# A two-layer graph attention kernel: another order of two products, weight sums on GpSimd, bias mixing in other slots, and idle matmuls at both ends

## Chip, cores and metric

One core of one Trainium2 chip runs the whole program. The metric is the device time of one execution in microseconds (us).

## What is computed

Two layers over 128 batches of 64 nodes with 512 features (8192 tokens), 16 heads of 32. Each layer is attention among the 64 nodes of a batch under an adjacency mask, a projection, a residual and a layer norm:

```python
qkv = (x @ Wqkv + bqkv).reshape(b, n, 3, h, dh)
scores = einsum('bhnd,bhmd->bhnm', q, k) / sqrt(dh)
attn = softmax(where(adj + eye > 0, scores, -inf))
y = einsum('bhnm,bhmd->bhnd', attn, v) @ Wproj + bproj
x = layernorm(x + y)
```

## The kernel before

**Tiling.** Tokens come in groups of 512 (16 groups a layer, 32 stages in all). A stage k has four slots p = 0 to 3, written (k, p); a slot handles one pair of batches (128 tokens, number 4k + p) and computes one quarter of q and k of group k + 1. Every engine walks the slots in a loop of its own; semaphores tie the loops together, and the order within each loop is written out by hand. All fp32 products are split in a high and a low part (`x_hi`, `x_lo`, `wqk_hi`, `wqk_lo`), so one product is three matmuls per half of the contraction.

**The products.** The first two groups of a layer compute q and k plainly (`plain_product`, L587). All later groups use a scheme of seven products of 128x256 blocks, `A11, A12, S2, S3, S1, S4, A22` (L558), which need sums of blocks of the weights (`S...`) and of x (`T...`). `A11`, `S2`, `S1`, `S4` add up in one PSUM bank (the chain bank); ScalarE saves it after each (`save_chain`, L896), and the next of them waits for that. `A12` goes to the side bank (bank 3, which is also the bank of the projection), and waits until VectorE has added the last projection to the residual (`residual`, L1118). `S3` and `A22` go to the difference bank; `A22` waits for VectorE's `add_diff(r, 1)` (L1077).

**TensorE's slot** is: scores (L646), `A11, A12, S2, S3`, half of the values (L614), the transposes of the last pair's probabilities (L659), `S1`, the other half of the values, attend (L676), `S4`, `A22`, and the projection of the last pair (L700, then L705).

**VectorE's slot** is: mask (L1084), row maximum (L1090), subtract (L1092), `add_side` (L1069), `normalise` of the pair two back (L1130), the low parts of weights where a slot in the table `LATE` came just before (`split_pair`, four of L1047), `add_diff` (L1077), row sum (L1098), reciprocal, `split_y` (L1109), scale (L1105), `add_diff`, weight sums where the tables say so (`sum_pair`, L1143 to L1152), transposes of x (L1035, slots 0 and 1), bias mixing (L1160, L1163) and `residual` (L1118, L1121, L1124).

**GpSimd's slot** is: `add_bias` (L1278), in slot 2 the four sums of x (`sum_x`, L1317), in slot 3 the low parts of x (L1323), `inverse_deviation` of the last pair (L1285, L1287), which waits for the end of VectorE's `residual`, and then the weight sums of table `SUMS` (`sum_pair`, four operations, L1300 to L1309).

**Weights.** ScalarE makes the high parts of the summed weights at the end of a slot of `LATE` (L818), as soon as the sums are there, and VectorE makes the low parts in the next slot. In layer 0 the sums of the weight pairs 2 and 3 are VectorE's, at the end of the slots (0, 2) and (0, 3). In layer 1 they are GpSimd's, in (17, 0) and (17, 1). The projection's bias is mixed with the value bias by VectorE in (1, 3) and (2, 0) and multiplied on TensorE in `MIX_SLOT` (2, 1), L712.

**Ends.** TensorE's first matmul waits for x and the first weights. At the end the last pair has no other work beside it: transposes, attend, projection, residual, norm, store follow one another.

Of the kernel before, what the change touches and what calls it, by code (L numbers as in the profile page):

```python
# [12 lines left out]
P = 128  # L13
NODES = 64
E = 512
# [5 lines left out]
STAGES = TOKENS // GROUP  # L21
# [6 lines left out]
ALL_PAIRS = 2 * LAYER_PAIRS  # L28
LAST = 2 * STAGES - 1
RING = 5  # L30

EPS = 1e-5
MASKED = -3.0e38
# [30 lines left out]
def x_order(group):  # L64

    if group == 0:
        return B11, B12, B21, B22
    if group == 1:
        return B11, B12, B21, B22
    if plain(group):  # L70
        return (B11, B21, B12, B22) if plain(group - 1) else (B11, B21, B22, B12)
    if plain(group - 1):

        return T2, T3, T1, T4, B11, B21, B12, B22
    return B11, B21, T2, T3, T1, B22, T4, B12


X_COUNT = {}
# [26 lines left out]
def summed_groups(group):  # L105
# [5 lines left out]
LATE_V = {(STAGES - 1, 0): (0, 1)}  # L111


LATE = {(0, 0): (0, 0, SUMMED), (0, 1): (0, 1, SUMMED), (0, 2): (0, 2, SUMMED), (1, 0): (0, 3, SUMMED),
        (STAGES - 2, 0): (1, 0, PLAIN), (STAGES - 2, 1): (1, 1, PLAIN),
        (STAGES - 1, 1): (1, 2, PLAIN),
        (STAGES, 2): (1, 0, SUMMED), (STAGES, 3): (1, 1, SUMMED),
# [2 lines left out]
LAST_PLAIN = (STAGES - 1, 1), (1, 3, PLAIN)  # L120


SUMS = {(STAGES + 1, 0): (1, 2), (STAGES + 1, 1): (1, 3)}
DVE_SUMS_LAST = {(0, 2): (0, 2), (0, 3): (0, 3), (STAGES, 2): (1, 0)}
DVE_SUMS_WITHIN = {(STAGES, 3): (1, 1)}

MIX_SLOT = (2, 1)


def transposed(k, p):  # L130
# [17 lines left out]
def build(nc, x, adj, weights, out):  # L148
    ctx = ExitStack()
    with ctx:  # L150
# [210 lines left out]
        def _(sp):  # L361
# [79 lines left out]
            def stage(k):  # L441
                n, layer = PAIRS * k, int(k >= STAGES)
                for p in range(PAIRS):

                    if k == 0 and p >= 2:

                        sp.wait_ge(w_lo_done, w_count(0, p - 2, S4))
                        load_pair(0, p)
                    if (k, p) == (1, 2):

                        sp.wait_ge(w_lo_done, w_count(0, 3, S4))
                        sp.dma_start(w_raw[:], proj_rows(1)).then_inc(mixed_raw_loaded, 16)
# [67 lines left out]
        def _(pe):  # L520
# [191 lines left out]
                nc.tensor.matmul(bank, ones[:], proj_raw(layer)[:, 0, :], start=True, stop=True).then_inc(bias_mixed, 1)  # L712

            pe.wait_ge(consts_done, 6)
            for half in range(2):
                for v in range(PAIRS):
                    values(v, half)
# [8 lines left out]
            def slot(k, p):  # L726
# [10 lines left out]
                elif plain(k + 1):  # L737
                    plain_product(r, 0, 0)
                    plain_product(r, 0, 1)
                    if within:  # L740
                        plain_product(r, 1, 0)
                        if pair > 0:
                            transpose_probs(pair - 1, k)
                        values(group + within[0], 0)
                        if pair > 0:
                            attend(pair - 1, k)
                        plain_product(r, 1, 1)
                        values(group + within[0], 1)
                    else:
                        plain_product(r, 1, 0, (0,))  # L750
                        transpose_probs(pair - 1, k)
                        plain_product(r, 1, 0, (1,))
                        plain_product(r, 1, 1, (0,))
                        attend(pair - 1, k)
                        plain_product(r, 1, 1, (1,))
                elif within:
                    for e in (A11, A12, S2, S3):
                        product(r, e)
                    values(group + within[0], 0)
                    transpose_probs(pair - 1, k)  # L760
                    if (k, p) == MIX_SLOT:

                        pe.wait_ge(side_done, chained(r) + 1)
                        mix_bias(1, acc[:, 3, :])
                    product(r, S1)
                    values(group + within[0], 1)
                    attend(pair - 1, k)
                    product(r, S4)
                    product(r, A22)
                else:  # L770
                    for e in (A11, A12, S2, S3):
                        product(r, e)
                    transpose_probs(pair - 1, k)
                    product(r, S1)
                    attend(pair - 1, k)
                    product(r, S4)
                    product(r, A22)
# [6 lines left out]
            for k in range(2 * STAGES):  # L784
                for p in range(PAIRS):
                    slot(k, p)

            transpose_probs(ALL_PAIRS - 1, LAST + 1)
            attend(ALL_PAIRS - 1, LAST + 1)
            project(ALL_PAIRS - 1)  # L790


        @block.scalar
        def _(act):
# [157 lines left out]
            def slot(k, p):  # L952
# [16 lines left out]
                if seven:  # L969
                    save_chain(r, 0)  # L970
                    split_next(p == 3, B11)
                    save_chain(r, 1)
                    split_next(p == 3, B21, T2)
                for half in LATE_V.get((k, p), ()):
                    split_v(1, half)
                if pair > 0:
# [8 lines left out]
                if pair > 0:  # L985
                    split_y(pair - 1, k)
                if seven:
                    split_next(p == 3, T3)
                    save_chain(r, 3)
                    split_next(p == 3, T1)  # L990
                if eight:
# [26 lines left out]
        def _(dve):  # L1018
# [182 lines left out]
            def slot(k, p):  # L1201
# [39 lines left out]
                    split_pair(*LATE[k, p])  # L1241
                if transposed(k, p):
                    transpose_x(k + 2, transposed(k, p))
                if (k, p) in ((1, 3), (2, 0)):
                    dve.wait_ge(mixed_raw_loaded, 16)
                    mix_bias(1, (0, 1) if k == 1 else (2, 3))
                if pair > 0:
                    residual(pair - 1)

# [10 lines left out]
        def _(pool):  # L1260
# [69 lines left out]
            def slot(k, p):  # L1330
# [5 lines left out]
                if k < LAST - 1:  # L1336
# [3 lines left out]
                        split_x(k + 2, ahead)  # L1340
                    if p == 3:
                        split_x(k + 2, x_order(k + 2)[len(ahead):])
                if pair > 0:
                    inverse_deviation(pair - 1)
                if (k, p) in SUMS:
                    sum_pair(*SUMS[k, p])

            for k in range(2 * STAGES):
                for p in range(PAIRS):
# [32 lines left out]
```

## Time and profile before

| what | value |
|---|---|
| three runs, us | 1812.9, 1813.85, 1815.21 (median 1813.85) |
| the profiled execution, us | 1814.64, span 1812.8 |
| TensorE matmuls busy | 1765.6 us (97%) |
| VectorE / ScalarE / GpSimd busy | 1517.4 / 887.9 / 825.8 us |
| mean granted TensorE clock | 0.993 |
| TensorE idle before L558, behind ScalarE's save (L896) | 10.8 us, 2 times |
| TensorE idle before L558, behind VectorE's residual (L1118) | 5.3 us, 3 times |

The span is what the engines' instructions cover; the execution's own time is 1.8 us longer. A busy share near 100% says that an engine has always something in its queue, not that it runs at its best. The granted clock is a share of full speed (2.4 GHz); 0.5 is 1.2 GHz.

### The profile page before, as it was taken

Reading aid. Unit: us, or ns where it says so; the run is one execution under the profiler, and the core shown is the slowest. Engines: PE = TensorE matmul, PEld = TensorE weight load, DVE = VectorE, ACT = ScalarE, POOL = GpSimd, SP = SyncE. Lnnn points to the kernel's source line nnn. Section 1 sums busy time; section 2 is a strip of 40 time slices with the busy share of each in tenths; the row PEclk is TensorE's granted clock in tenths of the full one; section 3 lists DMA queues with packets and bytes.
Section 4 is the critical chain, followed back from the end, with each engine's and each line's share of the span. In section 5 each row is a group of like instructions: output and inputs, shape, how many; then the busy total and the mean of one; then the engine's idle time right before and its main releaser. Section 6 shows DMA issues by size and latency. Waiting matters only on the chain.

```text
span 1812.8 us, 58307 instructions
## 1 busy us (share of the span) xinstructions
PE 1765.6 (97%) x25572; PEld 1500.2 (83%) x25572; DVE 1517.4 (84%) x1981; ACT 887.9 (49%) x1689; POOL 825.8 (46%) x760
## 2 busy tenths in 40 slices
PE   7989999999999999999999799999999999999996
PEld 5778888888888888888778688888888888888885
DVE  5788888888888888888868788888888888888887
ACT  5544444455444455445445344544544544554532
POOL 2435544455544455543325345544445544545511
PEclk9999999999999999999999899999999999999999
DMA  9132222222122222123323122212222212222111
GB/s 221 37 83 60 62 64 65 60 67 65 36 67 66 60 66 65 35 66 92 94 71 95 48 60 60 66 37 65 67 65 60 64 38 66 66 66 60 43 49 42
DMA packets 124524, 118.63 MB, mean 65 GB/s; under 512 B 8816, under 2 KB 88688, under 8 KB 124272
## 3 DMA queue, kind: packets, MB, share of 16 engines
q1 hardware_dynamic: 123632, 113.85, 25.3%
q8 instruction: 203, 3.33, 0.8%
q10 hardware_dynamic: 640, 1.05, 0.3%
q14 instruction: 49, 0.40, 0.1%
HBM read 81.31 MB, written 33.55 MB: 63 GB/s over the span
## 4 chain that ended last, share of the span: by engine, by line
PE 94%; DVE 3%; issue 1%; ACT 1%; POOL 1%; DMA 0%; SPq 0%; POOLq 0%; DVEq 0%; ACTq 0%
PE acc L558 34%; PE acc L614 19%; PE acc L700 13%; PE acc L705 6%; PE att L659 6%; PE att L646 6%; PE att L676 5%; PE acc L587 5%; PE att L614 1%; ACT probsT L915 0%; DMA x_in<-in_x 0%; DVE probs L1105 0%; DVE x_res L1118 0%; DVE stats L1121 0%; DVE row_max L1090 0%
## 5 line engine op out<-in xcount | busy, mean ns | idle before, releaser
L558 PE MATMUL acc<-x_hi,wqk_hi 128*128 128x256 f32 x1568 | 486.4, 310 | 16.1 <-ACT partial L896 10.8
L558 PE MATMUL acc<-x_lo,wqk_hi 128*128 128x256 f32 x1568 | 443.7, 283 | 0.0
L558 PE MATMUL acc<-x_hi,wqk_lo 128*128 128x256 f32 x1568 | 442.4, 282 | 0.0
L1285 POOL TENSOR_TENSOR var_eps<-mean_var,epsilon 128x1 f32<-128x1 f32 x128 | 24.7, 193 | 863.6 <-DVE mean_var L1124 863.6
L896 ACT ACTIVATE partial<-acc,bias_qkv 128x256 f32<-128x256 f32 x336 | 159.0, 473 | 420.7 <-PE acc L558 420.7
L558 PEld LDWEIGHTS acc<-x_hi,wqk_hi 128*128 128x128 f32 x1568 | 297.1, 190 | 43.0 <-issue 17.2
L558 PEld LDWEIGHTS acc<-x_lo,wqk_hi 128*128 128x128 f32 x1568 | 298.1, 190 | 0.2 <-issue 0.2
L558 PEld LDWEIGHTS acc<-x_hi,wqk_lo 128*128 128x128 f32 x1568 | 296.6, 189 | 0.0
L915 ACT ACTIVATE probsT<-att 128x1024 f32<-128x1024 f32 x123 | 126.5, 1029 | 311.3 <-PE att L659 311.3
L1092 DVE TENSOR_TENSOR probs<-probs,row_max 128x1024 f32<-128x1024 f32 x128 | 204.7, 1599 | 4.4
L1098 DVE TENSOR_REDUCE row_sum<-probs 128x16 f32<-128x1024 f32 x128 | 156.1, 1219 | 61.9 <-ACT probs L921 61.6
L700 PE MATMUL acc<-wvp_hi,yT_hi 128*128 128x512 f32 x512 | 203.3, 397 | 1.4 <-ACT yT_hi L926 1.4
L700 PE MATMUL acc<-wvp_lo,yT_hi 128*128 128x512 f32 x512 | 203.1, 397 | 0.0
L1323 POOL TENSOR_TENSOR x_lo<-x_in,x_hi 128x512 fp32r<-128x512 f32 x112 | 175.2, 1577 | 55.8 <-ACT x_hi L871 55.8
L614 PE MATMUL acc<-wvp_hi,x_hi 128*128 128x512 f32 x496 | 198.1, 399 | 0.0
L614 PE MATMUL acc<-wvp_hi,x_lo 128*128 128x512 f32 x496 | 196.5, 396 | 0.0
L1323 POOL TENSOR_TENSOR x_lo<-xT,x_hi 128x512 fp32r<-128x512 f32 x124 | 188.5, 1533 | 16.8 <-ACT x_hi L871 16.8
L614 PE MATMUL acc<-wvp_lo,x_hi 128*128 128x512 f32 x496 | 195.7, 395 | 0.0
L910 ACT ACTIVATE v_rows<-acc 64x256 f32<-64x256 f32 x496 | 187.0, 377 | 14.8 <-PE acc L614 10.6
L1105 DVE TENSOR_TENSOR probs<-probs,row_inv 128x1024 f32<-128x1024 f32 x128 | 180.0, 1406 | 0.3
L1278 POOL TENSOR_TENSOR x_res<-x_res,bias_out 128x512 f32<-128x512 f32 x128 | 166.9, 1304 | 0.0
L1090 DVE TENSOR_REDUCE row_max<-probs 128x16 f32<-128x1024 f32 x128 | 156.2, 1221 | 4.4
(101 smaller groups left out, 3293.4 us busy)
## 6 DMA issues: line engine op xcount, KB each, us to landing
x_res<-in_x SPq DMA_DIRECT2D x64, 256.0 KB, 2.7
hidden<-x_res SPq DMA_DIRECT2D x64, 256.0 KB, 2.1
x_in<-hidden SPq DMA_DIRECT2D x64, 256.0 KB, 4.9
x_res<-hidden SPq DMA_DIRECT2D x64, 256.0 KB, 2.7
out<-x_res SPq DMA_DIRECT2D x64, 256.0 KB, 2.1
x_in<-in_x SPq DMA_DIRECT2D x60, 256.0 KB, 5.3
w_raw<-in_L_gnn_Wqkv SPq DMA_DIRECT2D x96, 64.0 KB, 2.0
w_raw<-in_L_gnn_Wqkv SPq DMA_DIRECT2D x16, 128.0 KB, 6.3
```

The costliest lines, as they stand in the source:

```text
L558: last = nc.tensor.matmul(bank, w[:, e, kk, P * j:P * (j + 1)], xs[:, e, kk, :], start=(e in (A11, A12, S3) and kk == 0 and i == 0), stop= ...
L614: last = nc.tensor.matmul(bank, xs[:, e, kk, P * (t % 2):P * (t % 2 + 1)], w[:, 2 * half + kk, 0:E], start=(half == 0 and kk == 0 and i == 0),
L700: nc.tensor.matmul(acc[:, 3, :], yT_hi[:, blk, :], w[:, blk, E:2 * E], start=(blk == 0 and i == 0), stop=False, skip_group_check=True)
L896: nc.scalar.activation(partial[:, step, :], chain_bank, ACT.Identity, bias=bias).then_inc(chain_saved, 1)
L910: last = nc.scalar.activation(dst, src, ACT.Copy)
L915: nc.scalar.activation(probsT[:].rearrange("t (b c) -> t b c", b=2), turned_banks(k), ACT.Copy).then_inc(probsT_saved, 1)
L1090: nc.vector.tensor_reduce(row_max[:], heads, AX_X, ALU.max).then_inc(max_done, 1)
L1092: nc.vector.tensor_tensor(heads, heads, by_head(row_max[:]), ALU.subtract).then_inc(shifted_done, 1)
L1098: nc.vector.tensor_reduce(row_sum[:], heads, AX_X, ALU.add).then_inc(sum_done, 1)
L1105: nc.vector.tensor_tensor(heads, heads, by_head(row_inv[:]), ALU.mult).then_inc(probs_done, 1)
L1278: nc.gpsimd.tensor_tensor(x_res[:, pair % 4, :], x_res[:, pair % 4, :], bias_out[:, pair // LAYER_PAIRS, :], ALU.add).then_inc(x_res_done, 1)
L1323: nc.gpsimd.tensor_tensor(x_lo[:, e], x_source(e), x_hi[:, e].bitcast(F32), ALU.subtract).then_inc(x_lo_done, 1)
```

## The change

In every summed group `S3` is issued third and `S2` fourth; the order of the x blocks follows (`T3` ahead of `T2`), and ScalarE makes `T3` together with `T2`. In layer 0 the sums of the weight pairs 2 and 3 go from VectorE to GpSimd, into the slots (1, 0) and (1, 1), and their high and low parts follow. GpSimd's weight sums stand ahead of `inverse_deviation`. The bias mixing goes from (1, 3), (2, 0) and (2, 1) to (2, 2), (2, 3) and (3, 2). TensorE runs 40 fp32 matmuls on the identity before its first work, and 5, 4 and 3 matmuls of 512 columns between the steps of the last pair.

```diff
+WARM_TURNS = 40
@@ x_order
-    return B11, B21, T2, T3, T1, B22, T4, B12
+    return B11, B21, T3, T2, T1, B22, T4, B12
@@
-LATE = {(0, 0): (0, 0, SUMMED), (0, 1): (0, 1, SUMMED), (0, 2): (0, 2, SUMMED), (1, 0): (0, 3, SUMMED),
+LATE = {(0, 0): (0, 0, SUMMED), (0, 1): (0, 1, SUMMED), (1, 0): (0, 2, SUMMED), (1, 1): (0, 3, SUMMED),
@@
-SUMS = {(STAGES + 1, 0): (1, 2), (STAGES + 1, 1): (1, 3)}
-DVE_SUMS_LAST = {(0, 2): (0, 2), (0, 3): (0, 3), (STAGES, 2): (1, 0)}
+SUMS = {(1, 0): (0, 2), (1, 1): (0, 3), (STAGES + 1, 0): (1, 2), (STAGES + 1, 1): (1, 3)}
+DVE_SUMS_LAST = {(STAGES, 2): (1, 0)}
-MIX_SLOT = (2, 1)
+MIX_SLOT = (3, 2)
@@ SyncE: second projection weights
-                    if (k, p) == (1, 2):
+                    if (k, p) == (1, 3):
@@ TensorE
             pe.wait_ge(consts_done, 6)
+            for _turn in range(WARM_TURNS):
+                nc.tensor.matmul(acc[:, 0, 0:P], ident[:], ident[:], start=True, stop=True)
@@
-                    for e in (A11, A12, S2, S3):
+                    for e in (A11, A12, S3, S2):
@@
+            def idle(count):
+                for _ in range(count):
+                    nc.tensor.matmul(acc[:, 2, :], x_hi[:, B11, 0, 0:P], wvp_hi[:, 0, 0:E], start=True, stop=True)
+            pe.wait_ge(v_saved, ALL_PAIRS)
+            idle(5)
             transpose_probs(ALL_PAIRS - 1, LAST + 1)
+            idle(4)
             attend(ALL_PAIRS - 1, LAST + 1)
+            idle(3)
             project(ALL_PAIRS - 1)
@@ ScalarE
-                    split_next(p == 3, B21, T2)
+                    split_next(p == 3, B21, T3, T2)
@@
-                    split_next(p == 3, T3)
@@ VectorE
-                if (k, p) in ((1, 3), (2, 0)):
+                if (k, p) in ((2, 2), (2, 3)):
-                    mix_bias(1, (0, 1) if k == 1 else (2, 3))
+                    mix_bias(1, (0, 1) if p == 2 else (2, 3))
@@ GpSimd
+                if (k, p) in SUMS:
+                    sum_pair(*SUMS[k, p])
                 if pair > 0:
                     inverse_deviation(pair - 1)
-                if (k, p) in SUMS:
-                    sum_pair(*SUMS[k, p])
```

## Rows read from the trace of the kernel before

**Rows 1.** The page: busy time by engine, and the chain that ended last.

```profile
PE 1765.6 (97%) x25572; PEld 1500.2 (83%) x25572; DVE 1517.4 (84%) x1981; ACT 887.9 (49%) x1689; POOL 825.8 (46%) x760
...
PE 94%; DVE 3%; issue 1%; ACT 1%; POOL 1%; DMA 0%; SPq 0%; POOLq 0%; DVEq 0%; ACTq 0%
```

**Rows 2.** Windows, one per slot: length, TensorE busy, granted clock, DMA share, GB/s.

```profile
72.78:87.25 14.47, 14.36 (x185) 1.00 0.13 41
87.25:103.01 15.76, 14.45 (x185) 1.00 0.19 58
103.01:122.54 19.53, 15.80 (x203) 0.83 0.44 89
163.56:178.61 15.05, 13.74 (x203) 1.00 0.58 123
178.61:193.96 15.35, 14.86 (x205) 1.00 0.21 61
738.66:752.26 13.60, 13.60 (x204) 1.00 0.14 42
901.61:915.71 14.10, 14.10 (x186) 1.00 0.37 128
...
989.27:1002.96 13.69, 13.69 (x204) 1.00 0.74 154
1002.96:1023.63 20.67, 15.25 (x204) 0.83 0.11 36
1023.63:1044.21 20.58, 15.16 (x204) 0.92 0.09 27
```

**Rows 3.** Timeline, slot (17, 1): GpSimd, ScalarE, TensorE (start, duration, instruction, idle before).

```profile
1005.68 0.72 POOL L1300 TENSOR_TENSOR w_sum<-w_raw 128x256 f32<-128x256 f32 x1
...
1006.43 0.42 ACT L818 ACTIVATE wqk_hi<-w_sum 128x256 fp32r<-128x256 f32 x1 [4.97 <-POOL w_sum L1300]
...
1010.91 0.55 PE L558 MATMUL acc<-x_hi,wqk_hi 128*128 128x256 f32 x1 [5.42 <-ACT partial L896]
```

**Rows 4.** Timeline, slots (0, 3) and (1, 0): VectorE's first sum, TensorE's stall.

```profile
102.07 1.51 DVE L1143 TENSOR_TENSOR w_sum<-w_raw 128x256 f32<-128x256 f32 x1
...
108.56 0.55 PE L558 MATMUL acc<-x_hi,wqk_hi 128*128 128x256 f32 x1 [3.73 <-DVE x_res L1118]
```

**Rows 5.** Timeline, slot (0, 2): VectorE's residual, subtract and splits; GpSimd's last x sum.

```profile
72.89 0.69 DVE L1118 TENSOR_TENSOR x_res<-acc,x_res 128x512 f32<-128x512 f32 x1 [1.59 <-PE acc L705]
...
77.04 2.10 DVE L1092 TENSOR_TENSOR probs<-probs,row_max 128x1024 f32<-128x1024 f32 x1
...
81.93 2.18 DVE L1047 TENSOR_TENSOR wqk_lo<-w_raw,wqk_hi 128x256 fp32r<-128x256 f32 x3
...
81.69 1.47 POOL L1317 TENSOR_TENSOR x_in<-xT,x_in 128x512 f32<-128x512 f32 x1
```

**Rows 6.** Timeline, slot (17, 0): first matmuls of A11 and A22, VectorE's add_diff.

```profile
990.11 0.39 PE L558 MATMUL acc<-x_hi,wqk_hi 128*128 128x256 f32 x1
...
999.35 0.29 PE L558 MATMUL acc<-x_hi,wqk_hi 128*128 128x256 f32 x1
...
997.44 0.41 DVE L1077 TENSOR_TENSOR qk<-acc,partial 128x256 f32<-128x256 f32 x1
```

**Rows 7.** Timeline, the program's start: first values, one at full clock, first plain product, bias matmul; VectorE's second x_lo.

```profile
11.56 0.77 PE L614 MATMUL att<-wvp_hi,x_hi 128*128 128x512 f32 x1 [11.56 <-DVE x_lo L1040]
...
17.66 0.40 PE L614 MATMUL att<-wvp_lo,x_hi 128*128 128x512 f32 x1
...
25.62 0.40 PE L587 MATMUL acc<-x_hi,wqk_hi 128*128 128x512 f32 x1
...
48.04 1.02 PE L712 MATMUL acc<-probs,ones 128*128 128x512 f32 x2
...
15.00 0.69 DVE L1040 TENSOR_TENSOR x_lo<-xT,x_hi 128x512 fp32r<-128x512 f32 x1 [0.69 <-ACT x_hi L871]
```

**Rows 8.** Windows, as in rows 2, the last projection.

```profile
1802.80:1806.20 3.40, 3.40 (x10) 0.50 0.14 50
```

## The prediction, on record before the result

> **What bounds the kernel now.** I read the page first: TensorE is busy 97% of the span, and it carries 94% of the chain that ended last [rows 1]. So only two things can move the time: gaps and slow stretches of TensorE, and what it is made to do in addition. Next I cut the span into slots, one window each, and compared them. An undisturbed summed slot takes 13.60 us, a plain one 14.10 [rows 2]. The reader is to see which windows are longer, and at which granted clock. There are four kinds.
>
> (a) Layer 0, slots (0, 2), (0, 3), (1, 0): 14.47, 15.76 and 19.53 us against 14.10, 14.10 and 13.60, so 0.37 + 1.66 + 5.93 = 7.96 us too long. The timeline says why: VectorE makes four weight sums at the end of (0, 3), its residual comes late, and A12 waits 3.73 us for it [rows 4]. The clock of that slot is 0.83 [rows 2]: TensorE restarts at 1.2 GHz.
>
> (b) Layer 1, slots (17, 1) and (17, 2): 20.67 and 20.58 us, 14.05 us too long. GpSimd begins its sums only at 1005.68, behind `inverse_deviation`, which waits for the residual; ScalarE has stood 4.97 us before the first high part, and S2 has waited 5.42 us for ScalarE's save, again with a cold restart [rows 3].
>
> (c) Slots (2, 0) and (2, 1): 15.05 and 15.35 us, 3.2 us too long together; here VectorE mixes the bias and TensorE multiplies it [rows 2].
>
> (d) 30 of the summed slots, above all the first of each stage, take 0.06 to 0.09 us more than 13.60, as (17, 0) does [rows 2]; the loss lies at S2, which waits for the save of A11.
>
> Outside the slots: the first values run at 0.43 us a matmul (14 from 11.56 to 17.66), then at 0.234 (34 from 17.66 to 25.62) [rows 7], and the last projection has 3.4 us at half clock [rows 8].
>
> **Sums off VectorE in layer 0.** Without them the slots (0, 3) and (1, 0) have what a plain and a summed slot have elsewhere. The 0.37 us of (0, 2) stays: it lies ahead of the sums. Gain 7.96 - 0.37 - 0.08 = 7.5 us, the idle 3.73 us and the cold restart among it.
>
> **What it costs.** The low parts of pairs 2 and 3 move to VectorE's slots (1, 1) and (1, 2), and there GpSimd works beside them. The critical wait is A22's, on `add_diff`. In (17, 0), with GpSimd quiet during the four splits, `add_diff` starts 997.44 - 989.27 = 8.17 us after the slot's start and ends at 8.58; A22 starts at 999.35, so 10.08 after it [rows 2, 6]. The margin is 1.5 us. In (0, 2), with GpSimd's four x sums beside VectorE, the splits end at 81.93 + 2.18 = 84.11, 11.33 us after the slot's start: `subtract` takes 2.10 us, and each split waits for an x sum of 1.47 us to end [rows 5]. The operations of the two engines take turns. So:
> - (1, 2) gets just this company (x sums and four splits): add_diff ends at 11.33 + 0.41 = 11.74, 1.66 us behind A22's place, and VectorE comes into the slot about 0.95 us late from (1, 1). Stall 2.7 us.
> - (1, 1): the four weight sums, 0.72 us each [rows 3] and 0.8 apart, meet subtract, normalise and two splits, together about 2.4 us more. Stall 0.4 at A22 and 0.15 at the next A12: 0.55 us.
> - (1, 0) has no splits: no loss.
> Sum 3.25 us; from below 0 (GpSimd finds gaps), from above 3.73 us, the longest VectorE stall of the trace [rows 4], for each of the two.
>
> The Trainium skill (SBUF — State Buffer, section "Who interferes with whom") speaks against this move: a VectorE operation with two SBUF inputs and a GpSimd operation that reads SBUF share a port pair under an exclusive lock, held for the whole instruction. The row of `subtract`, 2.10 us, agrees [rows 5]. By durations of operations without turns, the moved work would be free; by the rule it costs the stalls above.
>
> **Sums ahead of `inverse_deviation` in layer 1.** GpSimd can then begin on pair (1, 2) in (17, 0), right behind `add_bias`; its raw weights have long landed. For pair (1, 3) SyncE's load waits for splits in (17, 0) and lands some 3 us before GpSimd comes to it. ScalarE finds its sums ready, so the 14.05 us of waiting and cold restarts go. In their place, by the same turns:
> - (17, 0): all four splits meet a weight sum: add_diff ends 4 x 0.8 = 3.1 us or so later, at 11.7, against 10.08: 1.65 us, and 0.14 at A12.
> - (17, 1): as (1, 1), but with VectorE already 0.95 us behind: 1.1 + 0.1.
> - (17, 2): as (1, 2): 2.45.
> Sum 5.45 us, gain 14.05 - 5.45 = 8.6 us. From below: no gain at all if the sums still come late (then 14.05 stays); from above 14.05.
>
> **Cold clock.** The stalls of about 2.6 us in (1, 2) and (17, 2) lie between ones of the trace: 3.73 and 5.42 us were followed by half clock [rows 2 to 4], and small ones were not (0.37 and 1.66 us too long at clock 1.00) [rows 2]. A cold restart lasts about 3.4 us at half clock as in [rows 8], so about 1.5 us lost. I take it for one of the two: 1.5 us; bounds 0 and 3.
>
> **S3 ahead of S2.** S2 gets 0.7 us more for ScalarE's save, and the 30 small losses go: 30 x 0.08 = 2.4 us. S3's own wait (the last `add_diff`) lies ahead of the residual that A12 waits for anyway. S1 comes sooner after S2, but values (1.4 us) and transposes (0.8 us) lie between, and the save takes under 0.5. Bounds 0 and 2.7 (0.09 each).
>
> **Bias mixing.** In (2, 2) it fits VectorE's slack. In (2, 3) it meets GpSimd's low parts of x, as in (1, 3) before, so A12 of (3, 0) stalls by 1.2 where (2, 0) lost 1.45. The matmul takes its 1.02 us [rows 7] wherever it is, and waits a little longer in a slot with x sums. Altogether 2.9 for 3.2: gain 0.3; bounds -0.7 and 1.5. SyncE's loads behind it have slots of slack.
>
> **The start.** PE's 40 matmuls wait for GpSimd's constants at about 2.2 us. The bias matmul, fp32 with 512 columns, is two passes in 1.02 us at full clock [rows 7], so a pass of 128 columns is about 0.11 and 0.21 cold. Cold lasted 17.66 - 11.56 = 6.1 us last time [rows 7]; here the clock should rise near 7.5 us, after some 25 of the 80 passes, and the other 55 take 6 us: done at 13.4. That is 1.9 us behind the data, but then the 48 values take 48 x 0.234 = 11.2 us, and B12 (15.00 + 0.69 = 15.69) is in time for the 13th. End 24.7 against 25.62: gain 0.95. From below: all 80 passes cold, 17 us, done at 19.3, values until 30.5, a loss of 5; from above 14 x 0.2 = 2.7.
>
> **The end.** The idle matmuls (5, 4, 3 of 0.234 us) fit waits of 1.6, 1.2 and 0.7 us; only the last is tight (0.1 us). If they keep the clock up, the half-clock stretch of 3.4 us [rows 8] goes: gain 1.4; bounds -0.5 and 1.5.
>
> **Sum.** -7.5 + 3.25 - 8.6 + 1.5 - 2.4 - 0.3 - 0.95 - 1.4 = -16.4 us. The profiled execution took 1814.64 us, 1.8 over its span, and becomes 1798.2; the median of the runs is 0.8 lower, which gives 1797.5. I say 1798.
>
> **Rivals.** About 0.2% (3.6 us) is what a measurement of this kernel tells from no change.
> 1. *The turns cost nothing* (chance 0.15). VectorE's delay stays within slack, as in all slots 2 and 3, where GpSimd works beside it and TensorE doesn't wait (13.60 [rows 2]). Against: no such slot has splits too. Then 3.25, 5.45 and 1.5 us go: 1798 - 10.2 = 1788.
> 2. *Every turn costs more, and each restart is cold* (0.17). Stalls of 3.7 us in (1, 2) and (17, 2), both cold, (17, 0) cold as well, and the warm matmuls slower than hoped: +2.3 + 3 + 2 = 1805.
> 3. *The sums don't come earlier in layer 1* (0.05): GpSimd, busy with the low parts of x until (17, 0), or the weights' load, is late. Then 8.6 us are not gained: 1806.5. For it: GpSimd starts on `add_bias` of (17, 0) only some 4 us into the slot. Against: ScalarE asks for the sums 10 us later.
> 4. *Slower* (0.04): S2's save now comes after two more matmul groups and S1 waits for it in each of 112 summed slots. It decides from 0.15 us a slot (112 x 0.15 = 16.8); at 0.25 us the time is 1798 + 28 = 1826. Against it: about 2 us of other work between S2 and S1.
> 5. *No net change* (0.03): the warm matmuls all cold (+6) with rival 3 (+8.6): 1812.6.
> My forecast has 0.56, with a range of its own of 1793 to 1803.
>
> **Range and chances.** 1789 to 1806 leaves out rivals 4 and 5, most of 1 below, and half of 3. Faster 0.93, same 0.03, slower 0.04.
>
> **What would show it.** Slots (0, 3) and (1, 0) at 14.1 and 13.6; slots (17, 1), (17, 2) at 14.8 and 16 to 17.5 rather than 20.6; (1, 2) at 16 to 18; TensorE waiting at A22 for L1077 there, which no row shows now; first slots of a stage at 13.60; the first values at 13.4 with 0.234 us from the first one; the last window at clock 1.00. Wrong would be the forecast if (17, 1) stays at 20, if summed slots everywhere grow, or if A22 never waits.

## The result, and the profile after

The change made the kernel faster: 1787.53 us against 1813.38 us, medians of four runs each. The ratio is 0.9854, with a 95% interval of 0.9836 to 0.9871. I had predicted 1798 with a range of 1789 to 1806, so the gain was larger than forecast and the time lies below the range. The profiled execution took 1786.05 us with a span of 1784.3; that is 28.5 us less span than before.

I read the page of the kernel after first, the two lines that answer to [rows 1].

```profile
PE 1760.6 (99%) x25664; PEld 1503.3 (84%) x25664; DVE 1478.8 (83%) x1973; ACT 889.0 (50%) x1689; POOL 822.2 (46%) x768
...
PE 93%; DVE 4%; issue 1%; ACT 1%; POOL 0%; POOLq 0%; DVEq 0%
```

TensorE's busy time fell by only 5.0 us, although it got 92 matmuls more (80 passes of the warm ones and 12 idle ones), and its share rose to 99%: most gaps are gone. VectorE keeps 4% of the chain. The windows, one per slot as in [rows 2], say where. The rows are, in this order, (0, 3), (1, 0), (1, 1), (1, 2), (3, 0), (3, 2), one regular slot in the middle of layer 0, then (17, 0), (17, 1) and (17, 2). The columns are length, TensorE busy, granted clock, DMA share, GB/s.

```profile
86.02:100.11 14.09, 14.09 (x186) 1.00 0.27 78
100.11:113.61 13.50, 13.50 (x203) 1.00 0.59 118
113.61:127.11 13.50, 13.50 (x203) 1.00 0.14 41
127.11:142.90 15.79, 13.74 (x203) 1.00 0.24 72
210.41:224.78 14.37, 13.72 (x203) 1.00 0.63 129
238.29:253.40 15.11, 14.64 (x206) 1.00 0.25 71
725.91:739.41 13.50, 13.50 (x204) 1.00 0.11 34
975.39:989.96 14.57, 13.73 (x203) 1.00 0.60 126
989.96:1003.82 13.86, 13.74 (x203) 1.00 0.21 66
1003.82:1022.95 19.13, 16.50 (x204) 0.82 0.09 29
```

Three things are to be seen. The long slots of before went: (0, 3) from 15.76 to 14.09, (1, 0) from 19.53 to 13.50, (17, 1) from 20.67 to 13.86. New waits came: (1, 2) has 2.05 us without a busy TensorE, (17, 0) 0.84, (17, 2) 2.63 and a clock of 0.82 besides. And a slot that nothing disturbs takes 13.50 us, where I had taken 13.60 for undisturbed [rows 2]. That last, smallest difference is the largest item, because nearly every summed slot has it.

The two new waits in TensorE's timeline, with VectorE's and GpSimd's instructions ahead of the first (start, duration, engine, line, instruction, idle before it and its releaser):

```profile
136.32 1.46 POOL L1329 TENSOR_TENSOR x_in<-xT,x_in 128x512 f32<-128x512 f32 x1
...
136.57 2.17 DVE L1059 TENSOR_TENSOR wqk_lo<-w_raw,wqk_hi 128x256 fp32r<-128x256 f32 x3
138.66 0.41 DVE L1089 TENSOR_TENSOR qk<-acc,partial 128x256 f32<-128x256 f32 x1
...
139.22 0.36 PE L559 MATMUL acc<-x_hi,wqk_hi 128*128 128x256 f32 x1 [2.05 <-DVE qk L1089]
...
1015.95 0.41 DVE L1089 TENSOR_TENSOR qk<-acc,partial 128x256 f32<-128x256 f32 x1
...
1016.50 0.55 PE L559 MATMUL acc<-x_hi,wqk_hi 128*128 128x256 f32 x1 [2.63 <-DVE qk L1089]
```

A22 waits for `add_diff` (now L1089), as no row of before showed. In (1, 2) it starts 139.22 - 127.11 = 12.11 us after the slot's start, against 10.08 in a slot without splits beside sums [rows 2, 6]. The last three splits take 2.17 us together while a sum of x of 1.46 us runs beside them.

The two ends, first the start (warm matmuls, first of the values, first plain product), then two windows that answer to [rows 8]: the projection of the last pair but one, and behind it the whole of the last pair.

```profile
2.19 10.74 PE L718 MATMUL acc<-ident 128*128 128x128 f32 x80 [2.19 <-POOL eye L1284]
12.69 0.48 PE L615 MATMUL att<-wvp_hi,x_hi 128*128 128x512 f32 x1
...
24.41 0.39 PE L588 MATMUL acc<-x_hi,wqk_hi 128*128 128x512 f32 x1
```

```profile
1766.70:1770.10 3.40, 3.40 (x10) 0.51 0.21 77
1770.10:1778.40 8.30, 8.03 (x98) 1.00 0.09 33
```

The values begin 1.13 us later than in [rows 7] and end 1.21 us earlier. The last pair runs at full clock, but the stretch at half clock is not gone: 3.4 us of it lie in the projection just ahead. How much of either end is the change's work is taken up below, under the ends alone.

The ledger by slots, from the two profiled executions. A summed slot that moved for another reason as well is split by taking 0.10 us of it for the swap. The half clock in (17, 2) is priced against another execution with the same stall and full clock there, 16.38 us (the kernel with 30 warm matmuls, below): 19.13 - 16.38 = 2.75.

| part | predicted, us | measured, us |
|---|---|---|
| S3 ahead of S2, all summed slots | -2.4 | -13.0 |
| sums off VectorE: (0, 3), (1, 0) | -7.5 | -7.6 |
| new stalls in (1, 1), (1, 2) | +3.25 | +2.2 |
| order in (17, 0), (17, 1), (17, 2), without half clock | -8.6 | -9.8 |
| half clock behind a stall | +1.5 | +2.8 |
| bias mixing in other slots | -0.3 | -0.8 |
| start, this pair of executions | -0.95 | -1.2 |
| end, this pair of executions | -1.4 | -1.1 |
| sum | -16.4 | -28.5 |

### The profile page after: what moved, and what is told of

Its sections match the earlier page's. It is cut to its first block, busy times and chain, and to the rows that moved or that the text cites. A ratio compares the mean times of both kernels' runs of the same rounds, so it can differ in the third digit from the quotient of the medians.

```text
span 1784.3 us, 58491 instructions
## 1 busy us (share of the span) xinstructions
PE 1760.6 (99%) x25664; PEld 1503.3 (84%) x25664; DVE 1478.8 (83%) x1973; ACT 889.0 (50%) x1689; POOL 822.2 (46%) x768
## 3 DMA queue, kind: packets, MB, share of 16 engines
q10 hardware_dynamic: 640, 1.05, 0.3%
## 4 chain that ended last, share of the span: by engine, by line
PE 93%; DVE 4%; issue 1%; ACT 1%; POOL 0%; POOLq 0%; DVEq 0%
PE acc L559 32%; PE acc L615 18%; PE acc L701 13%; PE acc L706 7%; PE att L660 6%; PE att L647 6%; PE att L677 5%; PE acc L588 5%; DVE wqk_lo L1059 1%; PE att L615 1%; PE acc L718 1%; DVE row_max L1102 0%; ACT probsT L928 0%; DVE probs L1096 0%; DVE x_res L1130 0%
## 5 line engine op out<-in xcount | busy, mean ns | idle before, releaser
L559 PE MATMUL acc<-x_hi,wqk_hi 128*128 128x256 f32 x1568 | 473.9, 302 | 6.3 <-DVE qk L1089 5.5
L1290 POOL TENSOR_TENSOR x_res<-x_res,bias_out 128x512 f32<-128x512 f32 x128 | 194.0, 1516 | 0.0
L923 ACT ACTIVATE v_rows<-acc 64x256 f32<-64x256 f32 x496 | 186.4, 376 | 14.8 <-PE acc L615 10.6
L1335 POOL TENSOR_TENSOR x_lo<-x_in,x_hi 128x512 fp32r<-128x512 f32 x112 | 163.1, 1467 | 42.3 <-ACT x_hi L884 42.3
L1130 DVE TENSOR_TENSOR x_res<-acc,x_res 128x512 f32<-128x512 f32 x128 | 88.5, 691 | 105.6 <-PE acc L706 105.6
```

Source lines behind the costliest of these rows:

```text
L559: last = nc.tensor.matmul(bank, w[:, e, kk, P * j:P * (j + 1)], xs[:, e, kk, :], start=(e in (A11, A12, S3) and kk == 0 and i == 0), stop= ...
L923: last = nc.scalar.activation(dst, src, ACT.Copy)
L1290: nc.gpsimd.tensor_tensor(x_res[:, pair % 4, :], x_res[:, pair % 4, :], bias_out[:, pair // LAYER_PAIRS, :], ALU.add).then_inc(x_res_done, 1)
L1335: nc.gpsimd.tensor_tensor(x_lo[:, e], x_source(e), x_hi[:, e].bitcast(F32), ALU.subtract).then_inc(x_lo_done, 1)
```

## The experiments

Each kernel of an experiment is the one before or the one after with the edit shown. The ratio is to the kernel before on the same chip, with its 95% interval. The theory to test was that the extra gain is S2's; its rivals were that it comes from the order in which the blocks of x are made, or that it is spread over the other parts.

### The swap alone (kernel before)

```diff
-    return B11, B21, T2, T3, T1, B22, T4, B12
+    return B11, B21, T3, T2, T1, B22, T4, B12
-                    for e in (A11, A12, S2, S3):
+                    for e in (A11, A12, S3, S2):
-                    split_next(p == 3, B21, T2)
+                    split_next(p == 3, B21, T3, T2)
-                    split_next(p == 3, T3)
```

> Only the order of the two products is changed: S3 in front of S2, T3 in front of T2. The prediction's theory (only the 30 slots that start S2 late lose 0.08 us there): 2.4 us faster. The new theory (in every summed slot of before, S2 begins when ScalarE's save ends, and a matmul that begins on a wait costs 0.10 us more than one in a stream, though TensorE shows busy): 112 slots, of which about 80 give 0.10 and 30 give 0.16 to 0.19, so 12 to 13 us faster, about 1801, and regular summed slots at 13.50 us. A rival: the 0.10 us in the changed kernel came from something else in it (the sums, the bias mixing); then regular slots stay at 13.60.

It took 1800.65 us; ratio 0.9921 (0.9906 to 0.9936), 14.9 us below the kernel before on the same chip. Over all slots its trace is 14.07 us shorter. Of that, 12.75 us lie in 107 regular summed slots: about 0.10 us in some 78 of them and 0.16 to 0.19 in 28. The rest is the balance of five slots with stalls or a pause in them, among them (2, 0) with -0.81. Windows of two of its regular slots:

```profile
731.64:745.14 13.50, 13.50 (x204) 1.00 0.12 42
704.64:718.14 13.50, 13.50 (x204) 1.00 0.67 137
```

So one edit alone brings what I had put at 2.4 us. Where it was hidden shows in the groups by line (count, then busy us and mean ns of one, then idle before), first in the kernel before, then with the swap:

```profile
L558 PE MATMUL acc<-x_hi,wqk_hi 128*128 128x256 f32 x1568 | 486.4, 310 | 16.1 <-ACT partial L896 10.8
L558 PE MATMUL acc<-x_lo,wqk_hi 128*128 128x256 f32 x1568 | 443.7, 283 | 0.0
```

```profile
L558 PE MATMUL acc<-x_hi,wqk_hi 128*128 128x256 f32 x1568 | 474.1, 302 | 13.9 <-ACT partial L896 9.4
```

The loss was booked as work. The group that holds the first matmul of every product was 486.4 - 474.1 = 12.3 us busier before, with as many matmuls of the same shape; and its neighbour takes 283 ns. The two means do not meet when the wait is gone, 302 against 283: in both kernels the first matmul of `A11`, `S1` and `S4`, behind scores, transposes and attend, is longer too (0.36 to 0.39 us). Product by product it is `S2` alone that changes. Now the place itself, in the kernel before: the last matmul of A12, the first two of S2, and ScalarE's save of A11.

```profile
740.92 0.28 PE L558 MATMUL acc<-x_hi,wqk_lo 128*128 128x256 f32 x1
741.04 0.39 PE L558 MATMUL acc<-x_hi,wqk_hi 128*128 128x256 f32 x1
741.26 0.28 PE L558 MATMUL acc<-x_lo,wqk_hi 128*128 128x256 f32 x1
...
740.51 0.48 ACT L896 ACTIVATE partial<-acc,bias_qkv 128x256 f32<-128x256 f32 x1 [3.35 <-PE acc L558]
```

The save ends at 740.99. How long it takes from such an end to the matmul that it releases, a long wait of the kernel before shows: the save ahead of S2's stall in (17, 1) is

```profile
1010.30 0.47 ACT L896 ACTIVATE partial<-acc,bias_qkv 128x256 f32<-128x256 f32 x1
```

and S2 starts 1010.91 - (1010.30 + 0.47) = 0.14 us after its end [rows 3]. Behind VectorE's `add_diff` it is the same: 139.22 - (138.66 + 0.41) = 0.15 us, and 1016.50 - (1015.95 + 0.41) = 0.14. So S2, whose turn comes at 741.04, is free at about 741.13. The trace shows no gap: it starts the matmul on its turn, records 0.39 us for it instead of 0.28, and has the second follow after 0.22 us instead of 0.12. In the kernel after, S2 comes fourth:

```profile
728.89 0.28 PE L559 MATMUL acc<-x_hi,wqk_lo 128*128 128x256 f32 x1
729.01 0.28 PE L559 MATMUL acc<-x_hi,wqk_hi 128*128 128x256 f32 x1
729.13 0.28 PE L559 MATMUL acc<-x_lo,wqk_hi 128*128 128x256 f32 x1
...
727.76 0.48 ACT L909 ACTIVATE partial<-acc,bias_qkv 128x256 f32<-128x256 f32 x1 [3.35 <-PE acc L559]
```

Its save ended at 728.24, 0.77 us ahead, and the 0.10 us is gone.

The kernel before has two slots that tell the same without any edit. In (2, 0) and (2, 1) `A12` had to wait for a residual that the mixing had held up, so the save of `A11` was early for S2: in (2, 1) it ends at 180.94, 0.51 us ahead of S2, and S2's first matmul is as short as its neighbours. In (2, 0) the save is 1.6 us ahead, and again nothing is lost.

```profile
181.45 0.29 PE L558 MATMUL acc<-x_hi,wqk_hi 128*128 128x256 f32 x1
...
180.47 0.47 ACT L896 ACTIVATE partial<-acc,bias_qkv 128x256 f32<-128x256 f32 x1 [3.35 <-PE acc L558]
```

The other 30 slots, with 0.16 to 0.19 us, are not slots with a later save: it ends 0.05 us ahead of S2's turn there as in the rest. They are those in which TensorE's code waits for one more semaphore ahead of S2, for a block of x in the first slot of a stage or for the low parts of the weights in the stages 1 and 17. That this second wait costs the 0.07 us is a reading of the code beside the rows; no run separates it.

### S2 behind half of the values instead (kernel before)

```diff
-                    for e in (A11, A12, S2, S3):
+                    for e in (A11, A12):
                         product(r, e)
                     values(group + within[0], 0)
+                    for e in (S2, S3):
+                        product(r, e)
```

> The kernel before with its products in the old order, but the first half of the values (six matmuls, 1.4 us) moved in front of S2. If what costs is that S2 begins on a wait for the save of A11, this hides the save as well as S3 does: 11 to 13 us faster, regular summed slots at 13.50 us, except in the three slots without values. If instead the order of the banks or of the x blocks matters (S3 in front of S2 as such), no change: 13.60.

It took 1799.3 us; ratio 0.9909 (0.9892 to 0.9925). S2 stays ahead of S3, and no block of x is made in another order, so the gain is not S3's and not T3's: whatever stands between A12 and S2 gives it. Its 107 regular slots are 12.76 us shorter. In its timeline the last of the values and the first two of S2:

```profile
723.20 0.40 PE L614 MATMUL acc<-wvp_lo,x_hi 128*128 128x512 f32 x1
723.43 0.28 PE L558 MATMUL acc<-x_hi,wqk_hi 128*128 128x256 f32 x1
723.54 0.28 PE L558 MATMUL acc<-x_lo,wqk_hi 128*128 128x256 f32 x1
```

### The kernel after without the swap

```diff
-    return B11, B21, T3, T2, T1, B22, T4, B12
+    return B11, B21, T2, T3, T1, B22, T4, B12
-                    for e in (A11, A12, S3, S2):
+                    for e in (A11, A12, S2, S3):
-                    split_next(p == 3, B21, T3, T2)
+                    split_next(p == 3, B21, T2)
+                    split_next(p == 3, T3)
```

> The changed kernel with S2 in front of S3 again. New theory: loses what the swap gave, 11 to 13 us, so about 1799 to 1801 and regular slots at 13.60; the prediction's theory: 2.4 us, 1790. The stalls at A22 in the slots (1, 2) and (17, 2) stay at 2 to 2.7 us in both.

It took 1798.6 us; ratio 0.9906 (0.9891 to 0.9921), against 0.9854 and 0.9845 for the kernel after in two series, so the swap is worth 0.5 to 0.6% on this side as well. Windows of a first and a later regular slot, and of (3, 0):

```profile
704.73:718.41 13.68, 13.68 (x204) 1.00 0.63 129
732.01:745.62 13.61, 13.61 (x203) 1.00 0.12 39
211.14:226.46 15.32, 13.74 (x204) 1.00 0.57 121
```

The 0.10 and 0.18 us come back. The stalls at A22 are 2.47 us in (17, 2) and, a little below what was expected, 1.73 in (1, 2). Beside them (3, 0) is 0.95 us longer than in the kernel after. My reading: the swap has T3 made earlier, so GpSimd's low parts of x end earlier and meet less of VectorE's mixing. Two runs bear it out in (2, 0), where the mixing lies without the change: TensorE's stall there is 1.31 us in the kernel before, 1.32 with S2 moved behind the values and the blocks of x in the old order, and 0.51 with the swap.

### Sums, order and mixing without swap and ends (kernel before)

This kernel has every line of the change but the swap, the warm and the idle matmuls.

```diff
+LATE = {(0, 0): (0, 0, SUMMED), (0, 1): (0, 1, SUMMED), (1, 0): (0, 2, SUMMED), (1, 1): (0, 3, SUMMED),
...
+SUMS = {(1, 0): (0, 2), (1, 1): (0, 3), (STAGES + 1, 0): (1, 2), (STAGES + 1, 1): (1, 3)}
+DVE_SUMS_LAST = {(STAGES, 2): (1, 0)}
+MIX_SLOT = (3, 2)
...
+                if (k, p) in SUMS:
+                    sum_pair(*SUMS[k, p])
                 if pair > 0:
                     inverse_deviation(pair - 1)
```

> The kernel before with all of the moved weight sums, GpSimd's sums ahead of its deviations, and the bias mixing in its new slots, but no swap and no idle matmuls. By the changed kernel's slots: layer 0 from (0, 3) to (1, 2) 7.6 - 2.2 = 5.4 us less, layer 1 stage 17 7.3 less, mixing 0.8 less: 13 to 14 us faster, near 1800. If the parts hindered each other or needed the swap, it would be less than 10 us faster.

It took 1798.72 us; ratio 0.9906 (0.9892 to 0.9921). By slots the trace is 14.9 us shorter: (0, 3) -1.66, (1, 0) -5.86, (1, 2) +1.95, (2, 0) -1.38, (2, 1) -1.75, (3, 0) +1.89, (3, 2) +1.50, (17, 0) +0.88, (17, 1) -6.82, (17, 2) -4.22; every other slot is within 0.02 us. The first two make 7.5 us, as predicted. With 12.75 us of the swap these are nearly the whole 28.5. The rival that the surplus is spread over the parts fails.

### GpSimd's order alone (kernel before)

```diff
+                if (k, p) in SUMS:
+                    sum_pair(*SUMS[k, p])
                 if pair > 0:
                     inverse_deviation(pair - 1)
-                if (k, p) in SUMS:
-                    sum_pair(*SUMS[k, p])
```

> The kernel before with one edit: GpSimd's weight sums ahead of its deviation. The prediction gave this 8.6 us less 1.5 for a cold restart; the changed kernel's slots (17, 0) to (17, 2) show 7.4 less with a cold restart and some 10 without one. So 7 to 10 us faster; without this being a cause of its own (if the sums needed the swap) under 3.

It took 1802.07 us; ratio 0.994 (0.9926 to 0.9953), 12.3 us below the kernel before on the same chip. Windows of (17, 0), (17, 1), (17, 2):

```profile
988.78:1003.35 14.57, 13.91 (x203) 1.00 0.63 131
1003.35:1017.21 13.86, 13.86 (x204) 1.00 0.21 67
1017.21:1033.22 16.01, 13.89 (x203) 1.00 0.11 35
```

Against [rows 2] that is +0.88, -6.81 and -4.57, together -10.5 us where the term was -8.6. The waiting went as said. The stalls in its place are smaller: 14.05 - 10.5 = 3.55 us instead of 5.45. A stall of 2.12 us in (17, 2) is followed by full clock here. The trace is a further 1.17 us shorter at the start and 1.55 in the last slot, which the edit doesn't touch and which differ between executions of unchanged code (see the ends alone).

This run also isolates what the two engines do to each other, as VectorE's code is untouched. Its last three low parts in (17, 0), first in the kernel before with GpSimd quiet beside them, then here with GpSimd's sums:

```profile
996.43 1.08 DVE L1047 TENSOR_TENSOR wqk_lo<-w_raw,wqk_hi 128x256 fp32r<-128x256 f32 x3
```

```profile
996.48 2.71 DVE L1047 TENSOR_TENSOR wqk_lo<-w_raw,wqk_hi 128x256 fp32r<-128x256 f32 x3
```

The same work takes 2.71 us instead of 1.08, `add_diff` starts 10.34 us after the slot's start instead of 8.17, and `A22` waits 0.66 us for it where it did not wait before.

### The mixing alone (kernel before)

```diff
-MIX_SLOT = (2, 1)
+MIX_SLOT = (3, 2)
-                    if (k, p) == (1, 2):
+                    if (k, p) == (1, 3):
-                if (k, p) in ((1, 3), (2, 0)):
+                if (k, p) in ((2, 2), (2, 3)):
```

> The kernel before with the bias mixing moved from (1, 3), (2, 0), (2, 1) to (2, 2), (2, 3), (3, 2), and nothing else. The prediction: 0.3 us faster, from -0.7 to 1.5. By the slots of the run with sums and mixing together, (2, 0) and (2, 1) give 3.1 us and (3, 0) and (3, 2) take 3.4: no change that can be measured. A rival, that the mixing in slots without transposes is free as it was meant, gives 1.5 to 2 us.

It took 1814.74 us; ratio 1.0003 (0.9995 to 1.0012): nothing. The slots say that it moves time and saves none: (2, 0) -1.37, (2, 1) -1.75, (3, 0) +1.64, (3, 2) +1.50. Window of (3, 0):

```profile
216.95:232.26 15.31, 13.73 (x203) 1.00 0.55 111
```

On the reading above, the 0.8 us of the ledger are the swap's work on (3, 0), and no gain of the mixing's own.

### The ends alone (kernel before)

```diff
             pe.wait_ge(consts_done, 6)
+            for _turn in range(40):
+                nc.tensor.matmul(acc[:, 0, 0:P], ident[:], ident[:], start=True, stop=True)
...
+            pe.wait_ge(v_saved, ALL_PAIRS)
+            idle(5)
             transpose_probs(ALL_PAIRS - 1, LAST + 1)
+            idle(4)
             attend(ALL_PAIRS - 1, LAST + 1)
+            idle(3)
             project(ALL_PAIRS - 1)
```

> The kernel before with nothing but the idle matmuls at both ends. By the changed kernel's trace the start gives 1.2 us and the end 1.0 us: 2.2 us faster than the kernel before (0.1%). The prediction had 2.35. If the clock at the start rises early by chance in the kernel before as well, only 1 us.

It took 1812.54 us; ratio 0.9993 (0.9984 to 1.0002), about 1.3 us. The term was 2.35 us for both ends; the interval reaches from a gain of 2.9 us to a loss of 0.4, so it neither confirms nor refutes it.

Against the trace of the kernel before, this trace has the start 1.27 us and the last slot with all behind it 1.52 us shorter. But that one trace is no fair measure, as the traces of the other experiments show:

| | without idle matmuls | with them |
|---|---|---|
| first plain product starts at, us | 24.35 to 25.62, mean 24.96 (six kernels) | 24.34 to 24.98, mean 24.57 (five kernels with 40) |
| from the start of slot (31, 3) to the end, us | 22.15 to 24.02, mean 23.19 (six) | 22.15 to 22.97, mean 22.59 (eight) |

The kernel before is the latest of its column at the start and one of the three near 24.0 us at the end. Its clock rose at 17.6 us, and in the five others with the same start between 14.4 and 16.9; at the end the stretch of half clock lies in another step from one execution to the next, with the idle matmuls too. So the means give 0.4 us at the start and 0.6 at the end, with ranges that overlap, and not the 1.2 and 1.1 of the ledger.

### The kernel after with 30 warm matmuls

```diff
-WARM_TURNS = 40
+WARM_TURNS = 30
```

> The changed kernel with 30 idle fp32 matmuls at the start instead of 40. In the changed kernel they end at 12.7 us, 1.2 us behind the data, and the second block of x is ready at 15.7. With 30 (20 passes of about 0.11 us less) they end near 10.6, the values begin at 11.4 and reach the second block at 14.3, where they wait until 15.7; so at most 0.3 us faster than 40, within what can be measured: same.

It took 1784.13 us; ratio 0.9836 (0.9823 to 0.985). The start is the same to 0.03 us (24.44 for 24.41 at the first plain product): the last ten warm matmuls give nothing and cost nothing that can be seen. The slot (17, 2) shows something else. Its window, in this kernel:

```profile
1004.02:1020.40 16.38, 13.73 (x205) 1.00 0.12 35
```

It stalls for 2.65 us at A22, and the clock stays at full. In the kernel after, 2.63 us in the same place were followed by half clock, and the slot took 19.13.

### The kernel after, run again

> The changed kernel as it is, on the chip and beside the kernel before that the next three are measured against. 1785 to 1790, with the spread of the first series: about 4 us apart as the stall in (17, 2) is followed by a cold restart or not, so a lower time goes with a granted clock of 0.999 and a higher one with 0.995.

It took 1784.99 us; ratio 0.9845 (0.9831 to 0.9858), the same as the first time. The four runs are 1783.96 and 1784.04 us at a mean granted clock of 0.999, 1785.93 at 0.998 and 1788.94 at 0.996; in the first series it was 1784.29 at 0.999, 1786.05 at 0.996, and 1789.0 and 1789.14 at 0.995. So one kernel spreads over 5 us, in step with its clock. About 1 us of it isn't the clock's: in the three executions near 1789 the device time is 2.5 to 2.8 us above the span, in the others 1.8. The profiled execution is that of 1788.94. Its windows of (1, 2) and (17, 2):

```profile
127.48:144.81 17.33, 15.27 (x203) 0.90 0.26 92
1005.72:1024.80 19.08, 16.44 (x211) 0.82 0.09 29
```

Here the stall of (1, 2), 2.06 us, is followed by half clock too; in the first execution 2.05 us were not.

### The kernel after with the stalls taken away

In the slots (1, 2) and (17, 2) VectorE makes the four low parts of weights behind its second `add_diff` instead of ahead of the first.

```diff
+                behind_diff = (k, p) in ((1, 2), (STAGES + 1, 2))
-                if in_front in LATE and in_front not in LOW_AT_ONCE:
+                if in_front in LATE and in_front not in LOW_AT_ONCE and not behind_diff:
                     split_pair(*LATE[in_front])
...
                     add_diff(r, 0)
+                if behind_diff:
+                    split_pair(*LATE[in_front])
```

> The changed kernel, with VectorE's four low parts of the slots (1, 2) and (17, 2) behind the second add_diff instead of in front of the first. Theory (turns of VectorE and GpSimd delay add_diff, and A22 waits for it): no wait at A22 in the two slots, which fall from 15.8 and 19.1 to 13.5 to 14.5 us; VectorE then ends the slot 1 to 2 us late, so up to 1 us of wait at the next A12. 3 to 6 us faster than the changed kernel, and no cold restart in (17, 2), so less spread. Rival (A22 waits for something else, such as GpSimd's x sums or ScalarE): the stalls stay at 2.1 and 2.6 us.

It took 1779.3 us; ratio 0.9809 (0.9796 to 0.9823), 5.7 us below the kernel after on the same chip. Windows of (1, 2), (17, 0) and (17, 2):

```profile
127.72:141.22 13.50, 13.50 (x204) 1.00 0.06 22
973.71:988.28 14.57, 13.73 (x203) 1.00 0.65 138
1002.11:1015.62 13.51, 13.51 (x203) 1.00 0.12 40
```

Both slots are undisturbed: 15.79 and 19.13 became 13.50 and 13.51. That shows the place that the prediction named: the splits ahead of `add_diff`, and not the number of VectorE's instructions in the slot, which is unchanged. That GpSimd's company is the other half of the cause is shown by the run with GpSimd's order alone, above. The spread went with the stalls: the four runs lie between 1778.73 and 1779.98 us, at clocks of 0.999 and 1.0. In all four the device time is 2.6 to 2.9 us above the span, for which no run gives a reason; by spans the edit is worth 6.5 us (medians 1783.15 and 1776.6).

### Both, and the splits behind in all five slots

> The changed kernel with 30 idle matmuls at the start and the low parts of (1, 2) and (17, 2) behind the second add_diff. The two edits in one: 1779 as with the second alone, at most 0.3 us less.

The kernel after with 30 warm matmuls and the edit above took 1777.43 us; ratio 0.98 (0.9787 to 0.9813). This is the lowest median of all, below both kernels; its interval overlaps with those of the kernels beside it.

```diff
-                behind_diff = (k, p) in ((1, 2), (STAGES + 1, 2))
+                behind_diff = (k, p) in ((1, 1), (1, 2), (STAGES + 1, 0), (STAGES + 1, 1), (STAGES + 1, 2))
```

> As the last, with the low parts behind the second add_diff in all five slots of stages 1 and 17 that have them beside GpSimd's sums. The waits at A22 in (17, 0) and (17, 1), 1.1 and 0.4 us of excess in the changed kernel, go: 1.2 us faster than the last. Against that, SyncE's load of the last raw weights waits for the low parts of (17, 0) and starts 5 us later, so GpSimd may wait for it; if that holds up ScalarE at its high parts, S2's wait for the save comes back and (17, 2) grows by 1 to 4 us.

With the splits behind in (1, 1), (17, 0) and (17, 1) as well it took 1778.2 us; ratio 0.9802 (0.9788 to 0.9815), no better. Its windows of (17, 0) and (17, 2):

```profile
975.29:988.81 13.52, 13.52 (x204) 1.00 0.54 99
...
1002.65:1016.50 13.85, 13.73 (x203) 1.00 0.10 32
```

The 1.05 us won in (17, 0) come back as 0.36 in (1, 2) and 0.34 in (17, 2): the splits of a slot without room go late into the next one. What is left over is less than a comparison of these two can tell.

## Why the prediction was too cautious

**The step that failed is "S3 ahead of S2": 30 x 0.08 = 2.4 us.** Measured is 12.75 us in the regular slots of the swap alone and 13.0 in the whole; even the upper bound of the term, 2.7, was far off. The mechanism I named was right (S2 waits for the save of A11, and 0.7 us of other work ahead of it hides the wait), but I counted it only in the 30 slots that were longer than 13.60. I took 13.60 for undisturbed because TensorE was busy for 13.60 of them [rows 2]. It was not: 107 of the 112 summed slots carried the short wait, 77 of them with 0.10 us and 30 with about 0.18. The other five are (2, 0) and (2, 1), where the save was early, and (1, 0), (17, 1) and (17, 2), where the wait was another or long. The trace of before had two signs of it that I didn't follow: the first matmul of S2 at 0.39 us with the second 0.22 us behind it, where A12's take 0.28 and 0.12, and a save that ends 0.05 us ahead of S2's turn when a release takes 0.14. With 77 x 0.10 + 30 x 0.18 = 13.1 us my sum would have been 1797.5 - 10.7 = 1786.8.

**Sums off VectorE in layer 0** (-7.5): measured -7.6, and -7.5 without the swap. (0, 3) and (1, 0) came out at 14.09 and 13.50, for 14.1 and 13.6.

**Turns between VectorE and GpSimd** (+3.25 in layer 0, 5.45 in layer 1): the place was right, at A22 behind `add_diff`, and so was the reason, as moving the splits showed. The sizes were somewhat high. (1, 2): 2.7 predicted, 2.3 above 13.50. (1, 1): 0.55 predicted, none seen, the slot took 13.50. (17, 0): 1.79 and 1.07; (17, 1): 1.2 and 0.36; (17, 2): 2.45 predicted, a stall of 2.63. Without turns these stalls would have been none: the three low parts take 1.08 us with GpSimd quiet and leave a margin of 1.5 us, and 2.71 us beside its sums. With that the trace agrees with the rule of the Trainium skill (SBUF — State Buffer, "Who interferes with whom") that I weighed there.

**Order in layer 1** (-8.6): -10.5 alone. Sums that come early enough removed all 14.05 us; the surplus is the smaller stalls.

**Cold clock** (+1.5 for one restart of 3.4 us): 2.8 us in the profiled execution, with half clock from 1015.8 to 1022.6, twice as long as the stretch I took from [rows 8]. A stretch of that length stood in the rows: (1, 0) of before has a mean of 0.83 over 19.53 us, which is half clock for 2 x 0.17 x 19.53 = 6.6 us [rows 2]. In another execution of the same kernel it came in both slots, and with 30 warm matmuls, in the profiled execution, in neither. So this term is no fixed number; it is most of the spread of 5 us between executions.

**Mixing** (-0.3): nothing by itself. **Start** (-0.95): the warm matmuls ended at 12.9 and the values began at 12.69, for 13.4, but 25.62 for the old end of the values was the latest of six executions; over the kept traces the gain is about 0.4 us. **End** (-1.4): the step "if they keep the clock up, the stretch goes" is not borne out. The last pair ran at 1.00, but 3.4 us at half clock lay just ahead of it, and over the kept traces the gain is about 0.6 us. Of neither is it shown that it is more than the spread.

**The rivals.** Rival 1, that the turns cost nothing, names 1788, within 1 us of the result, and is false all the same: TensorE waits 2.05 and 2.63 us where it says none. Its number came out by luck: the swap's missing 10.6 us are about the 10.2 that it takes away. Rival 2 holds in one point, that a restart can be longer than I said. Rivals 3 and 4 fail at (17, 1), 13.86 us, and at the regular slots, which became shorter. Rival 5 fails with its parts.

**What stays open.** Nearly every trace has one or two pauses of TensorE of 0.7 to 1.7 us in the middle of a stage, in changing places, that name no releaser; none of the comparisons rests on them. Why the same stall is followed by half clock in one execution and not in another isn't settled either. That the 0.10 us is the rest of the release time is worked out from rows. It agrees with the kernels in which other work stands ahead of S2 and with the two slots of before in which the save was early; between 0.05 and 0.51 us of lead there is no row, and why 30 slots lose 0.07 us more at the same lead is not shown.

## What to carry to other kernels

A TensorE that is busy for the whole of a window may still wait: look in the timeline at the first matmul behind a semaphore, whether it is longer than its neighbours of the same shape and the next one starts later, and whether the end of what releases it lies just ahead. The difference of the group's means is no price for it: (310 - 283) ns x 1568 is 42 us here, and 12.3 could be had, as a first matmul behind work of another kind is longer too. Before calling the shortest repeated stretch undisturbed, check that each release in it lies further ahead of its use than a hand-over takes, here up to 0.15 us. Where VectorE is slowed beside GpSimd, put its long operations behind the small one that another engine waits for; this was worth 5.7 us here. And take the price of a start or an end from several traces: here one trace gave 1.2 us where the others give 0.4.

## What the runs showed of the hardware

- The hand-over from the end of VectorE's `add_diff` or of ScalarE's save to the product that it releases took 0.14 to 0.15 us. The wait that was left of it, 0.10 us, appears in the trace as a longer matmul (0.39 us for 0.28) and as no idle time.
- Three low parts on VectorE (two inputs in SBUF) took 1.08 us alone and 2.71 us beside GpSimd's sums.
- Stalls of 2.05 and 2.06 us in the same place were followed by full clock in one execution and by half clock in another; so were 2.65 and 2.63 us. Where half clock followed, it lasted 3.4 or 6.8 us.
- Six kernels with the same start had their clock rise at 14.4 to 17.6 us, behind 7 to 14 matmuls of the values (one execution of each). The Trainium skill (TensorE: Matmul & The Clock Gate, "What's actually happening") says that the number of slow matmuls at a kernel's start varies from run to run; the traces agree.
- 80 passes of 128 columns at the start took 10.74 us, and in four other executions 10.78, 10.93, 11.49 and 11.70: where the clock rises within them is not fixed either.
